# Mixture-of-experts up projection of a small language model tower: row-stacked fp16 parts against two 64-row halves

## The chip, the core and the metric

The kernel runs on one core of a Trainium2 chip. A core has TensorE (PE; its weight loads are shown as PEld), VectorE (DVE), ScalarE (ACT), GpSimd (POOL) and the DMA queues issued from SyncE (SP). The metric is the device time of one execution in microseconds; of several runs, the median. All five engines run their own instruction stream and meet only at semaphores.

## What is computed

Tokens of 64 sequences of 128 positions go through an embedding stage, a state-space mixer and a mixture-of-experts layer. Only the last one is touched. Cut to what matters:

```python
D, H, E, K = (64, 256, 8, 2)
gate_scores = jnp.einsum('bsd,ed->bse', x, Wg) + bg          # x: layernormed, 64 features
topk_scores, topk_idx = jax.lax.top_k(gate_scores, K)
topk_probs = jax.nn.softmax(topk_scores, axis=-1)
combine = jnp.sum(topk_probs[..., None] * jax.nn.one_hot(topk_idx, E, dtype=x.dtype), axis=-2)
out = jnp.zeros_like(x)
for e in range(E):
    h = jax.nn.relu(jnp.einsum('bsd,hd->bsh', x, W1[e]) + b1[e])   # the up projection
    y = jnp.einsum('bsh,dh->bsd', h, W2[e]) + b2[e]                # the down projection
    out = out + combine[..., e:e + 1] * y
```

All eight experts are computed for every token; their hidden units, 8 x 256, are worked on as 16 chunks of 128. The input of the up projection has 64 features, and TensorE multiplies over up to 128 rows.

## The kernel before

**Precision by parts.** x (after its layernorm) and W1 are each split into a high fp16 part and a low fp16 part (the rest). Before, x is held transposed and twice: the tile `u2T` (128 x 512, fp16) has the 64 features' high part in rows 0-63 and their low part in rows 64-127. The weights `ew1_hi` and `ew1_lo` hold W1's high and low part, each of them twice, once in rows 0-63 and once in rows 64-127. So one matmul of 128 rows gives high x high plus low x high, and a second one adds high x low and low x low: two matmuls of 512 columns for a chunk. The gating does the same with `wg_hi` and `wg_lo`.

**Tiling and loops.** 64 sequences are 16 groups of 4, 512 token columns each. A first loop (`step`) makes the embedding, up to about 160 us. The second loop (`lstep`, index k from 0 to 18) is a software pipeline: in one step the mixer front works on group m = k, its back on o = k - 1, the mixture of experts on f = k - 2, and the output on r = k - 3. Steps 4 to 15 are a hardware loop; each engine has its own `lstep` with the same k. The up projection is live in 16 of these steps.

**Order on each engine.** The order is written out by hand, and an engine executes it strictly in order. On TensorE a step is: transposes of u2 (L1219), the mixer's projections (L1167, L1177), the gating (L1232), and then for n = 0 to 7 an up pair, chunks 2n and 2n + 1 (`up`, L1197), and the down products of the pair before (`down`, L1211), with other work between: after pair 0 `project_bc` (L1184), after pair 1 the transpose of `comb` (L1254), after pair 2 `project_z` (L1177), after pair 3 L1266, L1277 and L1287, after pair 6 the output products L1304. Last come `down(14)`, `down(15)` and the mixer's L1320.

**What the up projection waits for and who waits for it.** Even chunks go to PSUM bank 4, odd ones to bank 5 (`bank[4 + q % 2]`). `up(q)` waits until the relu of chunk q - 2 has emptied its bank (`hid_done`). The relus are dealt to two engines: `DVE_TURNS = [1, 3, 5, 7, 9]` (L907), all others on ACT (L637), so chunks 10 to 15 are all on ACT. A relu waits for `hid_ps`, which `up` raises at the last matmul of a chunk, and writes one of four `hid` buffers. `down(q)` waits for the relu of chunk q; its output is 64 rows of PSUM, the upper 64 for odd chunks, so the two chunks of a pair use different halves of TensorE's columns.

**DVE's part.** DVE fills u2T from PSUM (L960 copies all 128 rows to fp16, L962 subtracts in rows 64-127), then the gate scores, the top two, `comb`, relus in between, the mixer's exponents (L931) and mixing (L942), the expert sums `prod` (L917), and last u2 (L1052) and `yg` (L953), after which the next step's u2T copy follows. POOL makes powers (L545, L553, L564) and adds (L526, L534, L542).

**Setup.** `late_weights` prepares wg's parts, once, during the first loop.

Of the kernel before, what the change touches and what calls it, by code (L numbers as in the profile page):

```python
# [77 lines left out]
def build(nc, inp, out):  # L78
    with ExitStack() as ctx:
        def sb(name, shape, dt=F32):  # L80
            return ctx.enter_context(nc.sbuf_tensor(name, shape, dt))
# [34 lines left out]
        wg_hi = sb("wg_hi", [128, E], F16)  # L116
        wg_lo = sb("wg_lo", [128, E], F16)
# [65 lines left out]
        u2T = sb("u2T", [128, GT], F16)  # L183
# [522 lines left out]
        def _(dve):  # L706
# [73 lines left out]
            def late_weights():  # L780
# [7 lines left out]
                link(dve.tensor_copy(wg_hi[:, :], wg[:, :]))  # L788
                link(dve.tensor_tensor(wg_lo[:, :], wg[:, :], wg_hi[:, :], ALU.subtract))
# [109 lines left out]
            def lstep(k, slot):  # L899
# [56 lines left out]
                if live(f):  # L956
                    dve.wait_ge(u2T_ps, f + 1)
                    if after(f, 1):
                        dve.wait_ge(hid_ps, NQ * f)
                    dve.tensor_copy(u2T[:, :], bank[1][:, :]).then_inc(u2hi_ready, 1)  # L960
                    dve.wait_ge(u2hi_ready, f + 1)
                    dve.tensor_tensor(u2T[D:128, :], bank[1][D:128, :], u2T[D:128, :], ALU.subtract) \  # L962
                       .then_inc(u2lo_ready, 1)
# [104 lines left out]
        def _(pe):  # L1068
# [82 lines left out]
            def lstep(k, slot):  # L1151
# [36 lines left out]
                def up(q):  # L1188

                    if q == 0:  # L1190
                        pe.wait_ge(u2lo_ready, f + 1)
                    if q >= 2:
                        pe.wait_ge(*hid_done(q - 2, f))
                    elif after(f, 1):
                        pe.wait_ge(*hid_done(NQ + q - 2, f - 1))
                    for n, w_ in enumerate((ew1_hi, ew1_lo)):
                        ins = pe.matmul(bank[4 + q % 2][:, :], w_[:, half(q) * 128:(half(q) + 1) * 128], u2T[:, :],  # L1197
                                        start=(n == 0), stop=(n == 1))
                    ins.then_inc(hid_ps, 1)
# [25 lines left out]
                if live(f):  # L1225
# [4 lines left out]
                    for j in range(GB):  # L1230
                        for n, w_ in enumerate((wg_hi, wg_lo)):
                            ins = pe.matmul(bank[1][:, j * E:(j + 1) * E], u2T[:, j * T:(j + 1) * T], w_[:, :],  # L1232
                                            start=(n == 0), stop=(n == 1))
# [3 lines left out]
                for n in range(NQ // 2):  # L1237
                    if live(f):
                        up(2 * n)
                        up(2 * n + 1)  # L1240
# [120 lines left out]
```

## Time and profile before

| | |
|---|---|
| median of 3 runs | 635.63 us (632.92 to 636.61) |
| profiled execution, first to last instruction | 630.3 us |
| PE busy | 541.5 us, 86% |
| DVE busy | 514.9 us, 82% |
| ACT busy | 337.3 us, 54% |
| POOL busy | 302.9 us, 48% |
| granted TensorE clock over the span | 0.961 of full |
| matmuls of L1197 in the trace | 512 |

How to read it: the profile is one execution. Busy time of a matmul is modelled: those of L1197 show 0.38 us each, yet they start 0.22 us apart when nothing is in the way, because they run through the array one behind the other. So the distance of starts, not the mean duration, is what a matmul costs. "128*64" behind a PE operation means 128 rows and 64 columns of the array. A bracket at the end of a timeline row gives the engine's idle time just before it, and who ended it.

### The profile page before, as it was taken

The page shows a single profiled execution, that of the slowest core. Times are in us where ns is not written, and L with a number is a line of the kernel's source. Part 1 is how long each engine was busy: PE and PEld are TensorE (multiplying, and loading weights), DVE is VectorE, ACT ScalarE, POOL GpSimd, SP SyncE. Part 2 cuts the span into 40 slices and gives each one's busy share as a digit, 9 for nine tenths or more (in the row PEclk, how much of TensorE's full clock was granted, in tenths as well). Part 3 has the DMA queues.
Part 4 walks back from the last instruction along what each step waited for, and adds up shares of the span by engine and source line. Part 5 has one row for each costly group of instructions (what it writes and reads, how often), then busy time and mean ns, then how long its engine had stood idle before and what let it go on. Part 6 is the DMA issues. An engine that isn't in the chain of part 4 may idle for free.

```text
span 630.3 us, 12309 instructions
## 1 busy us (share of the span) xinstructions
PE 541.5 (86%) x3426; PEld 299.0 (47%) x3426; DVE 514.9 (82%) x1409; ACT 337.3 (54%) x606; POOL 302.9 (48%) x273
## 2 busy tenths in 40 slices
PE   0367776667999999999999999999999999997987
PEld 0145555445554545454545454554545454543424
DVE  1689988778798989898989888888989898989462
ACT  0356778754647464656554555465564646463332
POOL 2967875335162636353635344352626263536220
PEclk9998888667999999999999999999999999999999
DMA  5500000111042231404040404041413223120312
GB/s 116 116 1 2 0 2 2 71 68 67 24 117 58 87 76 68 114 31 134 8 134 8 134 8 134 9 133 27 118 48 100 66 76 98 45 68 9 69 38 56
DMA packets 28559, 40.01 MB, mean 63 GB/s; under 512 B 16691, under 2 KB 17654, under 8 KB 26358
## 3 DMA queue, kind: packets, MB, share of 16 engines
q1 hardware_dynamic: 21846, 37.86, 21.9%
q10 hardware_dynamic: 6688, 1.83, 1.8%
q8 instruction: 13, 0.21, 0.1%
q14 instruction: 12, 0.10, 0.1%
HBM read 37.20 MB, written 2.49 MB: 63 GB/s over the span
## 4 chain that ended last, share of the span: by engine, by line
PE 56%; DVE 18%; issue 12%; POOL 6%; ACT 4%; DVEq 1%; DMA 1%; SPq 0%; POOLq 0%; ACTq 0%
PE bank L1211 17%; PE bank L1197 13%; PE bank L1287 5%; PE bank L1320 4%; PE bank L1304 3%; PE bank L1266 2%; PE bank L1277 2%; DVE dec L931 2%; POOL inv L472 2%; PE bank L1167 2%; DVE u2T L960 2%; DVE hid L907 2%; DVE prod L917 2%; DVE topi L982 2%; PE bank L1219 1%
## 5 line engine op out<-in xcount | busy, mean ns | idle before, releaser
L637 ACT ACTIVATE hid<-bank,eb 128x512 f32<-128x512 f32 x176 | 115.2, 682 | 95.5 <-PE bank L1197 95.1
L1211 PE MATMUL bank<-hid,ew 128*64 128x512 f32 x512 | 136.5, 616 | 1.2 <-ACT hid L637 1.0
L1197 PE MATMUL bank<-u2T,ew_hi 128*128 128x512 f16 x256 | 97.7, 382 | 6.8 <-DVE hid L907 5.3
L526 POOL TENSOR_TENSOR dec<-dec,dskip_eye 128x512 f32<-128x512 f32 x64 | 80.5, 1270 | 37.6 <-DVE dec L942 37.6
L1197 PE MATMUL bank<-u2T,ew_lo 128*128 128x512 f16 x256 | 97.0, 379 | 0.0
L907 DVE TENSOR_SCALAR hid<-bank,eb 128x512 f32<-128x512 f32 x80 | 59.7, 747 | 33.7 <-PE bank L1197 33.7
L931 DVE SCALAR_TENSOR_TENSOR dec<-csb,cs,mask 128x128 f32<-128x128 f32 x256 | 82.1, 388 | 4.5 <-DVE score L968 4.2
L553 POOL TENSOR_TENSOR yrstd<-yvar,mhalf 128x4 f32<-128x4 f32 x16 | 16.3, 1018 | 129.3 <-DVE yvar L1022 129.3
L942 DVE SCALAR_TENSOR_TENSOR dec<-dec,dt,bank 128x128 f32<-128x128 f32 x256 | 69.8, 340 | 3.6 <-ACT dec L658 2.0
L1197 PEld LDWEIGHTS bank<-u2T,ew_hi 128*128 128x128 f16 x256 | 25.7, 100 | 68.2 <-ACT hid L637 37.7
L1211 PEld LDWEIGHTS bank<-hid,ew 128*64 128x64 f32 x512 | 28.8, 135 | 57.9 <-issue 46.9
L917 DVE SCALAR_TENSOR_TENSOR prod<-bank,eb,share 128x512 f32<-128x512 f32 x64 | 47.4, 744 | 8.1 <-DMA share<-share_dram 5.3
L645 ACT ACTIVATE xs<-bank 128x512 f32<-128x512 f32 x32 | 19.1, 598 | 62.8 <-PE bank L1167 62.8
L1320 PE MATMUL bank<-dec,xs 128*64 128x128 f32 x512 | 36.8, 289 | 9.2 <-POOL dec L526 9.2
L534 POOL TENSOR_TENSOR prod<-prod 128x512 f32<-128x512 f32 x30 | 42.9, 1430 | 1.4
L1167 PE MATMUL bank<-wc_hi,ut_parts 128*128 128x256 f16 x256 | 42.6, 290 | 0.0
L1320 PEld LDWEIGHTS bank<-dec,xs 128*64 128x64 f32 x512 | 34.4, 145 | 16.0 <-issue 9.0
L542 POOL TENSOR_TENSOR acc<-prod 128x512 f32<-128x512 f32 x15 | 19.0, 1268 | 43.8 <-DVE prod L917 43.8
L658 ACT ACTIVATE dec<-dec 128x512 f32<-128x512 f32 x64 | 35.0, 618 | 0.2
L1287 PE MATMUL bank<-wo,yg 128*128 128x128 f32 x256 | 34.1, 289 | 0.0
L1052 DVE TENSOR_TENSOR u<-h,rstd 128x512 f32<-128x512 f32 x16 | 25.5, 1593 | 9.2 <-POOL rstd L564 9.2
L1084 PE MATMUL bank<-wsc,shift_sb 97*128 97x512 f32 x32 | 22.3, 784 | 12.2 <-POOL wsc L485 11.9
(177 smaller groups left out, 1055.2 us busy)
## 6 DMA issues: line engine op xcount, KB each, us to landing
csb<-cs_dram SPq DMA_DIRECT2D x16, 1024.0 KB, 5.6
share<-share_dram SPq DMA_DIRECT2D x32, 512.0 KB, 5.9
out_tower<-res SPq DMA_DIRECT2D x16, 128.0 KB, 2.0
dec<-in_ew1T ACTq DMA_DIRECT2D x2, 512.0 KB, 9.1
prod<-in_convT SPq DMA_DIRECT2D x1, 768.0 KB, 12.5
ew<-in_ew2T ACTq DMA_DIRECT2D x1, 512.0 KB, 14.9
csb<-in_winT SPq DMA_DIRECT2D x2, 161.0 KB, 6.9
csb<-in_winT SPq DMA_DIRECT2D x1, 322.0 KB, 10.8
```

Of the source, the lines that this page charges most:

```text
L526: pool.tensor_tensor(dec[:, b], dec[:, b], dskip_eye[:, :, :], ALU.add).then_inc(skip_ready, 1)
L534: pool.tensor_tensor(prod[:, 0, :], prod[:, 0, :], prod[:, p, :], ALU.add) \
L637: act.activation(hid[:, q % 4, :], bank[4 + q % 2][:, :], ACT.Relu, bias=eb1[:, half(q):half(q) + 1]) \
L907: dve.tensor_scalar(hid[:, q % 4, :], bank[4 + q % 2][:, :], eb1[:, half(q):half(q) + 1], 0.0, ALU.add, ALU.max).then_inc(hid_dve, 1)
L917: dve.scalar_tensor_tensor(prod[:, p, :], down_bank(f + 2, p)[:, :], eb2[:, p:p + 1], share[:, p, :], ALU.add, ALU.mult).then_inc(prod_rea ...
L931: ins = dve.scalar_tensor_tensor(dec[:, b, i, :], csb[:, col, :], cs[:, bass.ds(m * (GB * NH) + col, 1)], mask[:, :], ALU.subtract, ALU.min)
L942: ins = dve.scalar_tensor_tensor(dec[:, b, i, :], dec[:, b, i, :], dt[:, bass.ds(m * (GB * NH) + (b * NH + i), 1)], bank[1][:, b * T:(b + ...
L1167: ins = pe.matmul(bank[2 * i][:, j * DI:(j + 1) * DI], u[:, seq, c0:c0 + T], w_[:, 0:DI], start=(n == 0), stop=(n == len(conv_parts) - 1))
L1197: ins = pe.matmul(bank[4 + q % 2][:, :], w_[:, half(q) * 128:(half(q) + 1) * 128], u2T[:, :], start=(n == 0), stop=(n == 1))
L1211: pe.matmul(down_bank(k, p)[e * D:(e + 1) * D, :], ew2[:, half(q), :], hid[:, q % 4, :], start=(j == 0), stop=(j == 1)).then_inc(down_done, 1)
L1287: ins = pe.matmul(bank[0][:, j * 2 * D:(j + 1) * 2 * D], yg[:, i, j * T:(j + 1) * T], wo[:, i].rearrange("p i d -> p (i d)"), start=(i == ...
L1320: ins = pe.matmul(bank[2 + i][hh * HD:(hh + 1) * HD, j * T:(j + 1) * T], xs[:, slot, j, 2 * i + hh, :], dec[:, j, 2 * i + hh, :], start=Tr ...
```

## The change

The high and the low part of x are two tiles now, `u2hi` and `u2lo`, both with all 128 rows filled (the 64 features twice). An up pair is no longer four matmuls of 128 rows but six of 64: the even chunk takes rows 0-63 of weights and input, the odd chunk rows 64-127. For each the three products high x high, high x low and low x high are made; low x low is left out. The six are interleaved, even and odd in turn, and the waits for both banks stand at the first product of each chunk. The gating keeps its matmuls of 128 rows: `wg_parts` has the high part of Wg in rows 0-63 and the low part in rows 64-127, and meets first `u2hi`, then `u2lo`.

```diff
-                link(dve.tensor_copy(wg_hi[:, :], wg[:, :]))
-                link(dve.tensor_tensor(wg_lo[:, :], wg[:, :], wg_hi[:, :], ALU.subtract))
+                link(dve.tensor_copy(wg_parts[:, :], wg[:, :]))
+                link(dve.tensor_tensor(wg_parts[D:128, :], wg[D:128, :], wg_parts[D:128, :], ALU.subtract))
...
-                    dve.tensor_copy(u2T[:, :], bank[1][:, :]).then_inc(u2hi_ready, 1)
+                    dve.tensor_copy(u2hi[:, :], bank[1][:, :]).then_inc(u2hi_ready, 1)
                     dve.wait_ge(u2hi_ready, f + 1)
-                    dve.tensor_tensor(u2T[D:128, :], bank[1][D:128, :], u2T[D:128, :], ALU.subtract) \
+                    dve.tensor_tensor(u2lo[:, :], bank[1][:, :], u2hi[:, :], ALU.subtract) \
                        .then_inc(u2lo_ready, 1)
...
-                def up(q):
-
-                    if q == 0:
+                def up_pair(q0):
+
+                    if q0 == 0:
                         pe.wait_ge(u2lo_ready, f + 1)
-                    if q >= 2:
-                        pe.wait_ge(*hid_done(q - 2, f))
-                    elif after(f, 1):
-                        pe.wait_ge(*hid_done(NQ + q - 2, f - 1))
-                    for n, w_ in enumerate((ew1_hi, ew1_lo)):
-                        ins = pe.matmul(bank[4 + q % 2][:, :], w_[:, half(q) * 128:(half(q) + 1) * 128], u2T[:, :],
-                                        start=(n == 0), stop=(n == 1))
-                    ins.then_inc(hid_ps, 1)
+                    for n, (w_, u_) in enumerate(((ew1_hi, u2hi), (ew1_hi, u2lo), (ew1_lo, u2hi))):
+                        for e in range(2):
+                            q, rows = q0 + e, slice(e * D, (e + 1) * D)
+                            if n == 0 and q0:
+                                pe.wait_ge(*hid_done(q - 2, f))
+                            elif n == 0 and after(f, 1):
+                                pe.wait_ge(*hid_done(NQ + q - 2, f - 1))
+                            ins = pe.matmul(bank[4 + e][:, :], w_[rows, half(q) * 128:(half(q) + 1) * 128],
+                                            u_[rows, :], start=(n == 0), stop=(n == 2))
+                            if n == 2:
+                                ins.then_inc(hid_ps, 1)
...
-                        for n, w_ in enumerate((wg_hi, wg_lo)):
-                            ins = pe.matmul(bank[1][:, j * E:(j + 1) * E], u2T[:, j * T:(j + 1) * T], w_[:, :],
+                        for n, u_ in enumerate((u2hi, u2lo)):
+                            ins = pe.matmul(bank[1][:, j * E:(j + 1) * E], u_[:, j * T:(j + 1) * T], wg_parts[:, :],
...
-                        up(2 * n)
-                        up(2 * n + 1)
+                        up_pair(2 * n)
```

## Rows read from the trace of the kernel before

**Rows 1.** The page: busy time by engine, chain by engine and by line

```profile
PE 541.5 (86%) x3426; PEld 299.0 (47%) x3426; DVE 514.9 (82%) x1409; ACT 337.3 (54%) x606; POOL 302.9 (48%) x273
...
PE 56%; DVE 18%; issue 12%; POOL 6%; ACT 4%; DVEq 1%; DMA 1%; SPq 0%; POOLq 0%; ACTq 0%
PE bank L1211 17%; PE bank L1197 13%; PE bank L1287 5%; PE bank L1320 4%; PE bank L1304 3%; PE bank L1266 2%; PE bank L1277 2%; DVE dec L931 2%; POOL inv L472 2%; PE bank L1167 2%; DVE u2T L960 2%; DVE hid L907 2%; DVE prod L917 2%; DVE topi L982 2%; PE bank L1219 1%
```

**Rows 2.** Stretches of one period: length; busy PE, PEld, DVE, ACT, POOL; clock; DMA

```profile
397.25:427.10 29.85, 28.82 (x188) 15.18 (x187) 26.35 (x75) 16.66 (x25) 14.07 (x12) 1.00 0.28 75
427.10:456.95 29.85, 28.71 (x188) 15.12 (x187) 26.34 (x75) 16.66 (x25) 14.07 (x12) 1.00 0.28 75
```

**Rows 3.** Chain of waits in order of time: start us, us, what

```profile
405.80 0.20 DVE comb L1006
...
406.04 0.60 PE bank L1254 x4
...
427.09 0.70 DVE u2T L960
```

**Rows 4.** Timeline of PE, one period: start us, us, line, operation, rows*columns, shapes

```profile
403.64 0.39 PE L1197 MATMUL bank<-u2T,ew_hi 128*128 128x512 f16 x1 [0.21 <-DVE hid L907]
...
406.04 0.60 PE L1254 MATMUL bank<-ident,comb 128*8 128x128 f32 x4 [0.79 <-DVE comb L1006]
406.48 0.38 PE L1197 MATMUL bank<-u2T,ew_hi 128*128 128x512 f16 x1
...
408.90 0.38 PE L1197 MATMUL bank<-u2T,ew_hi 128*128 128x512 f16 x1
...
412.86 2.03 PE L1287 MATMUL bank<-wo,yg 128*128 128x128 f32 x16
414.73 0.38 PE L1197 MATMUL bank<-u2T,ew_hi 128*128 128x512 f16 x1
...
415.38 0.38 PE L1197 MATMUL bank<-u2T,ew_lo 128*128 128x512 f16 x1
415.69 1.08 PE L1211 MATMUL bank<-hid,ew 128*64 128x512 f32 x4
416.70 0.39 PE L1197 MATMUL bank<-u2T,ew_hi 128*128 128x512 f16 x1
416.92 0.38 PE L1197 MATMUL bank<-u2T,ew_lo 128*128 128x512 f16 x1
...
418.68 0.39 PE L1197 MATMUL bank<-u2T,ew_hi 128*128 128x512 f16 x1
...
421.59 0.38 PE L1197 MATMUL bank<-u2T,ew_hi 128*128 128x512 f16 x1
...
424.32 2.05 PE L1320 MATMUL bank<-dec,xs 128*64 128x128 f32 x32
```

**Rows 5.** Timeline of DVE, same period

```profile
397.97 0.69 DVE L962 TENSOR_TENSOR u2T<-bank,u2T 64x512 f16<-64x512 f32 x1
...
405.97 0.75 DVE L907 TENSOR_SCALAR hid<-bank,eb 128x512 f32<-128x512 f32 x1
...
415.79 0.75 DVE L907 TENSOR_SCALAR hid<-bank,eb 128x512 f32<-128x512 f32 x1 [0.31 <-PE bank L1197]
...
423.78 1.64 DVE L1052 TENSOR_TENSOR u<-h,rstd 128x512 f32<-128x512 f32 x1 [0.59 <-POOL rstd L564]
```

**Rows 6.** Timeline of ACT, same period: the relus of chunks 10, 11 and 14, 15

```profile
417.34 1.27 ACT L637 ACTIVATE hid<-bank,eb 128x512 f32<-128x512 f32 x2 [1.29 <-PE bank L1197]
...
422.23 1.27 ACT L637 ACTIVATE hid<-bank,eb 128x512 f32<-128x512 f32 x2 [1.64 <-PE bank L1197]
```

**Rows 7.** Timeline of PE, 412.00 to 412.05: the last matmul of L1266 by itself

```profile
411.75 0.27 PE L1266 MATMUL bank<-cT,bT 64*128 64x128 f32 x1
411.95 0.27 PE L1277 MATMUL bank<-ones_col,ysum 128*128 128x1 f32 x1
```

**Rows 8.** Timeline of PEld, 406.75 to 406.80: the weight load of chunk 5

```profile
406.77 0.10 PEld L1197 LDWEIGHTS bank<-u2T,ew_hi 128*128 128x128 f16 x1 [0.19 <-DVE hid L907]
```

More of the change, by code:

```diff
@@ L115, in build @@
         wg = sb("wg", [128, E])
-        wg_hi = sb("wg_hi", [128, E], F16)
-        wg_lo = sb("wg_lo", [128, E], F16)
+        wg_parts = sb("wg_parts", [128, E], F16)
         bg = sb("bg", [128, E])
@@ L182, in build @@
         u2 = sb("u2", [128, GB, 2, D])
-        u2T = sb("u2T", [128, GT], F16)
+        u2hi = sb("u2hi", [128, GT], F16)
+        u2lo = sb("u2lo", [128, GT], F16)
         score = sb("score", [128, GB, E])
```

## Prediction

> **What bounds the kernel now.** I read the page first. TensorE (PE) is busy 86% of 630.3 us and holds 56% of the chain that ended last, VectorE (DVE) 18%; the up products (line 1197) are 13% of that chain and the down products (L1211) 17% [rows 1]. Next I read the table by stretches, because a share over the whole span says nothing of one step. The layer loop runs with a period of exactly 29.85 us, and in it PE is busy 28.8 us, DVE 26.35, ScalarE (ACT) 16.7 [rows 2]. There are 16 steps with an up projection; 13 of them (all but the first and the last two) repeat this period.
>
> Then the chain of waits in order of time, for one period. It has two halves. From the copy into u2T (397.25) to `comb` (405.80) it runs on DVE, and PE waits 0.79 us in front of line 1254 [rows 3, 4]. From line 1254 at 406.04 it runs on PE without a hole: up pairs 2 to 7, down pairs, L1266, L1277, L1287, L1304, then L1320 and L1219, after which DVE copies the next u2T at 427.09 [rows 3]. So PE time matters in the second half only, 21.05 us, and six of the eight up pairs lie there. Two things run close beside it. DVE has work almost without a hole from the relu of chunk 9 (415.79) to the next u2T copy; the longest wait in it is 0.59 us, for GpSimd (POOL) [rows 5]. And from chunk 10 on every relu is ACT's: two in a row take 1.27 us, so relu(15) ends at 422.23 + 1.27 = 423.50 [rows 6]; `down(15)` cannot begin before that, and L1320 follows it in the same columns.
>
> **The change, part by part.** *Matmuls.* Before, a pair is four matmuls of 128 rows, 0.216 us apart (414.73 to 415.38 is three spacings), so 0.86 us [rows 4]. After, it is six of 64 rows, three on rows 0-63 and three on rows 64-127. No row of the trace shows two row halves at work together. What it does show are two column halves: L1211, four passes of 512 columns in one down pair, takes 1.01 us from 415.69 to 416.70, and 32 instructions of 128 columns in L1320 take the 2.05 us in which L1287, on all columns, does 16 [rows 4]. Column halves overlap nearly in full. From this nearest row I take three slots of 0.216 = 0.65 us, 0.21 less per pair. The other end is no overlap: six slots, 1.29 us.
>
> *Changes of tile shape.* PE leaves the 64-row matmuls of L1266 with the last one at 411.75; its columns take 0.11 (L1287: 16 in 1.87 us), so it could go on at 411.86, but L1277 starts at 411.95: 0.09 lost [rows 4, 7]. The same 0.09 to 0.10 stands at every change to and from the 64-column form (415.38 + 0.216 = 415.60, next start 415.69) [rows 4]. The Trainium skill ("TensorEngine Tiling (Array Packing)", Key Properties) says that changing the tiling mode, not merely the tile, drains the engine. By that rule, the trace agrees, and it speaks against this change: the up pairs become a shape of their own. In the code they come before pairs 0, 1, 3, 4 and 7, where 128x128 work stands now, before pair 2, and after pair 0. Pairs 5 and 6 stand between down pairs and pay already. I take 0.10 each; the ends are 0 and 0.20.
>
> *Order.* `up_pair` goes even, odd, even, odd, even, odd, and the odd chunk's first product waits for relu(q-2) of the odd chunk. What stands behind that wait on PE: the even chunk's second and third product, and then the down pair. Also the even chunk is ready only with its third slot, 0.43 us after the pair's start, where before it was the second, 0.22 after it; ACT's relu of it starts that much later.
>
> *One period, by hand.* Relu(3) starts on DVE at 405.97 and PE's load behind it at 406.77, so a relu there is seen after 0.80, 0.05 past its end [rows 5, 8]. Pair 2: the even chunk at 406.48, the odd one held to 406.77, end 406.77 + 0.65 = 407.42; before 406.48 + 0.86 = 407.34. +0.08. Pair 3: 408.90 + 0.08 + 0.10 = 409.08, end 409.73, before 409.76. -0.03. Pair 4: 414.73 - 0.03 + 0.10 = 414.80, end 415.45, before 415.59. -0.14. Relu(9) moves to 415.65 and is seen at 416.45. Pair 5: 416.70 - 0.14 = 416.56, end 417.21, which is 0.36 earlier; but chunk 10 is ready with the product at 416.99 instead of 416.92, so relu(10) moves from 417.34 to 417.41 and relu(11) ends at 417.41 + 1.27 = 418.68, seen 418.73 [rows 4, 6]. Pair 6 could start at 418.68 - 0.36 = 418.32, its odd half waits to 418.73, end 419.38; before 419.55. -0.17: ACT has taken back the rest. Pair 7: 421.59 - 0.17 + 0.10 = 421.52; chunk 14 is ready with the product at 421.95 instead of 421.81, so relu(14), relu(15), `down(15)`, L1320, L1219 and the u2T copy all move by **+0.14 us**.
>
> The first half of the period absorbs its share: pair 0 has 0.1 more in front and 0.21 less in itself; pair 1 waits for relu(1) before its odd half (the load now starts 403.64, after which two matmuls stand; three slots then, end +0.21) and that lies in the 0.79 us of idle before L1254 [rows 4].
>
> *The rest.* The gating makes the same number of matmuls. The subtraction of u2T runs on 128 partitions instead of 64; both write 512 elements to a partition, and the copy of the same size on 128 partitions (L960) takes 0.70 us where the subtraction takes 0.69 [rows 3, 5]; nothing. The setup makes the same instructions, hidden behind the first loop. No DMA is added or moved.
>
> Sum: 13 x 0.14 = +1.8 us. The first step and the last two I price at zero, between -0.2 and +0.2 each. The profiled span of 630.3 us lies 5.3 us under the median of 635.63; nothing of the change lies outside the span, so I add the difference to the median: **637.4 us**. Two runs of this kernel can be told apart by about 0.5% (3.2 us).
>
> **The rivals.** (a) *A change of shape costs nothing*, since the row halves may differ from what L1266 shows. The same schedule: relu(3) still holds pair 2 (+0.08), pair 3 ends at -0.13, pair 4 at -0.35, chunk 10 comes 0.13 earlier, pair 6 ends at -0.36, chunk 14 is ready at -0.36 + 0.22 = -0.14. 13 x -0.14 = -1.9: 633.7 us. The 0.09 us of L1266 speak against it.
> (b) *PE alone sets the time*: eight pairs x 0.216 = 1.73 less, seven changes of shape 0.70 more, 1.03 x 16 = 16.5 less: 619.1 us. The 96% of PE in the period speaks for it; that 0.79 us of idle covers the first half, and ACT's 1.27 us pairs, speak against it.
> (c) *The loads of a 64-row tile are slow* (the slower side). Before, a load of 128 columns shows 0.10 us [rows 8], and after a drain it exposes no more than 0.01 of that (416.70 to 416.92) [rows 4]. If it exposed 0.10 more wherever a pair begins after a drain or a wait: pair 2 +0.18, pair 3 +0.07, pair 4 +0.06, pair 5 starts at +0.16, chunk 10 +0.37, pair 6 +0.23, pair 7 starts at +0.43, chunk 14 +0.65. 16 x 0.65 = +10.4: 646.0 us. Each 0.01 exposed is worth 0.05 a step, so with the forecast's own +0.14 the kernel is over 0.5% slower from about 0.01 on. L1266, fp32, gives no answer for fp16.
> (d) *The halves overlap only in part*: with slots of 0.28 us the pair is 0.84, the even chunk is ready 0.34 later than before instead of 0.21, relu(11) pushes pair 6, and chunk 14 comes to about +1.2. 16 x 1.2 = +19: 655 us. The Trainium skill ("TensorE: Matmul & The Clock Gate", Measured speedup vs the span model) gives 3.07x for four row tiles, a slot of 4/3.07 = 1.3 of the ideal one; an estimate from that page is 0.28 us, which would give this case; L1320's full rate speaks against it, and no run here shows it for rows.
> (e) *No overlap, one row half after the other*: the change does not do what it says. Pair 2 ends +0.51, each later pair adds 0.43, pairs 3, 4 and 7 also 0.10, chunk 14 comes at +2.53 + 0.65 = +3.2. 16 x 3.2 = +51: 687 us.
>
> **How the numbers follow.** Forecast 0.50, (a) 0.20, (b) 0.06, (c) 0.11, (d) 0.07, (e) 0.06. The forecast's own bounds, a change of shape from 0 to 0.20 and the step's hand-worked waits, are 633 to 642. Over 0.5% slower: 0.12 of the forecast's 0.50 and all of (c), (d), (e): 0.36. Over 0.5% faster: 0.04 of the forecast, half of (a), all of (b): 0.20. Same: 0.44. For 8 in 10 the range takes the forecast, most of (a) and (c): 632.5 to 646.5.
>
> **What would show it.** In the changed profile: even and odd products of a pair starting within 0.02 us of each other and 0.216 apart by number, so a pair of 0.65 (against (d), (e)); 0.09 to 0.10 between the end of L1287's columns and pair 4 (against (a)); a period of 29.9 to 30.1 us; less PE busy time with more idle before L1254 and, new, before the odd chunk of pairs 2 and 6, released by DVE's and ACT's relu; ACT's last two relus ending about 0.14 later after L1304's start than now. The prediction is wrong if DVE or the relus do not set pair 6 and the end of the step, so that the period falls under 29.6, or if a pair is longer than 0.7.

## The result, and the profile after

| | kernel before | changed kernel |
|---|---|---|
| median | 634.96 us (630.91 to 636.73, 20 runs) | 637.25 us (635.05 to 639.20, 20 runs) |
| ratio | 1 | 1.0038, 95% interval 1.0022 to 1.0053 |
| profiled execution | 630.3 us | 635.1 us |
| period of the layer loop | 29.85 us | 29.88 us |
| second half of it, transpose of `comb` to the next u2 copy | 21.05 us | 21.22 us |
| first half | 8.80 us | 8.66 us |
| step k = 16, copy to copy | 25.87 us | 26.84 us |
| from the copy of step k = 17 to the end | 28.17 us | 30.65 us |
| granted clock, mean of all runs with one recorded | 0.954 (82 runs on three occasions; 0.953, 0.955, 0.955) | 0.949 (20 runs) |

Forecast 637.4 us, measured 637.25: a little slower, within 0.5%. The sum came out right although two of its terms and the median that it started from did not, as the rest of this document shows.

The page of the changed kernel, lines that answer to [rows 1]: TensorE is busy 7 us longer, not shorter, and its share of the chain is 54% instead of 56%. Of the 7 us, 3.1 lie before the first u2 copy (99.3 against 96.2 us busy), 0.9 in the fourteen steps that follow it, and 3.0 in the last two steps with an up projection (45.6 against 42.6), where part of the time is at half clock. The up products by themselves show less, 181.2 us against 194.7. TensorE also counts as busy while the even chunk's matmul is in the array and the odd one still waits, so a wait inside a pair does not show as idle time.

```profile
span 635.1 us, 12821 instructions
...
PE 548.5 (86%) x3682; PEld 293.2 (46%) x3682; DVE 516.1 (81%) x1409; ACT 341.0 (54%) x606; POOL 302.6 (48%) x273
...
PE 54%; DVE 18%; issue 12%; POOL 7%; ACT 4%; DMA 3%; DVEq 1%; SPq 1%; POOLq 0%; ACTq 0%
```

Timeline of PE in one period of the changed kernel (start us, us, line; L1199 is the up product, L1214 down, L1256 the transpose of `comb`, L1289 and L1306 what were L1287 and L1304); it answers to [rows 4]:

```profile
407.05 0.60 PE L1256 MATMUL bank<-ident,comb 128*8 128x128 f32 x4 [0.58 <-DVE comb L1006]
407.59 0.58 PE L1199 MATMUL bank<-u2hi,ew_hi 64*128 64x512 f16 x2
...
410.09 0.39 PE L1199 MATMUL bank<-u2hi,ew_hi 64*128 64x512 f16 x2
...
415.81 0.39 PE L1199 MATMUL bank<-u2hi,ew_hi 64*128 64x512 f16 x2
416.04 0.38 PE L1199 MATMUL bank<-u2lo,ew_hi 64*128 64x512 f16 x2
416.25 0.38 PE L1199 MATMUL bank<-u2hi,ew_lo 64*128 64x512 f16 x2
416.56 1.08 PE L1214 MATMUL bank<-hid,ew 128*64 128x512 f32 x4
417.57 0.39 PE L1199 MATMUL bank<-u2hi,ew_hi 64*128 64x512 f16 x2
...
419.34 0.80 PE L1199 MATMUL bank<-u2hi,ew_hi 64*128 64x512 f16 x2
...
422.55 0.39 PE L1199 MATMUL bank<-u2hi,ew_hi 64*128 64x512 f16 x2
```

Each row of L1199 holds the even and the odd chunk's product. Pair 4 starts at 415.81, 416.04 and 416.25 and its down pair at 416.56: three slots, 0.65 us, plus 0.10 for the change of shape. A pair of row halves overlaps in full. Row 419.34 shows 0.80 us instead of 0.39: the odd product of pair 6 starts 0.41 later than the even one, held by relu(11). Row 407.59 shows the same of pair 2 with 0.58.

ACT's last two relus, TensorE's weight load for `down(15)`, and DVE's next u2 copy, of the same period:

```profile
423.40 1.27 ACT L637 ACTIVATE hid<-bank,eb 128x512 f32<-128x512 f32 x2 [1.74 <-PE bank L1199]
```

```profile
424.72 0.19 PEld L1214 LDWEIGHTS bank<-hid,ew 128*64 128x64 f32 x2 [0.37 <-ACT hid L637]
```

```profile
428.27 0.69 DVE L960 CAST u2hi<-bank 128x512 f16<-128x512 f32 x1
```

Relu(15) ends at 423.40 + 1.27 = 424.67, and the load for `down(15)` follows 0.05 us behind it: this wait is what carries the later relus into the end of the period.

Set against the start of the transpose of `comb`, the schedule worked and the trace are the same to 0.03 us:

| us after the transpose of `comb` | before | by hand | measured |
|---|---|---|---|
| pair 3 starts | 2.86 | 3.04 | 3.04 |
| pair 4 starts | 8.69 | 8.76 | 8.76 |
| pair 5 starts | 10.66 | 10.52 | 10.52 |
| pair 7 starts | 15.55 | 15.48 | 15.50 |
| relu(14) starts | 16.19 | 16.33 | 16.35 |
| next u2 copy | 21.05 | 21.19 | 21.22 |

### The profile page after: what moved, and what is told of

It is laid out like the page before. It is cut to its first block, busy times and chain, and to the rows that moved or that the text cites. A ratio compares the mean times of both kernels' runs of the same rounds, so it can differ in the third digit from the quotient of the medians.

```text
span 635.1 us, 12821 instructions
## 1 busy us (share of the span) xinstructions
PE 548.5 (86%) x3682; PEld 293.2 (46%) x3682; DVE 516.1 (81%) x1409; ACT 341.0 (54%) x606; POOL 302.6 (48%) x273
## 4 chain that ended last, share of the span: by engine, by line
PE 54%; DVE 18%; issue 12%; POOL 7%; ACT 4%; DMA 3%; DVEq 1%; SPq 1%; POOLq 0%; ACTq 0%
PE bank L1214 17%; PE bank L1199 12%; PE bank L1322 5%; PE bank L1289 4%; PE bank L1306 3%; PE bank L1268 2%; DMA share<-share_dram 2%; PE bank L1279 2%; DVE dec L931 2%; DVE prod L917 2%; PE bank L1167 2%; POOL inv L472 2%; DVE u2hi L960 2%; DVE hid L907 2%; PE bank L1256 2%
## 5 line engine op out<-in xcount | busy, mean ns | idle before, releaser
L1214 PE MATMUL bank<-hid,ew 128*64 128x512 f32 x512 | 144.7, 623 | 2.4 <-DVE prod L917 2.4
L1199 PE MATMUL bank<-u2hi,ew_hi 64*128 64x512 f16 x256 | 64.2, 387 | 8.9 <-DVE hid L907 6.4
L1214 PEld LDWEIGHTS bank<-hid,ew 128*64 128x64 f32 x512 | 28.9, 136 | 66.6 <-issue 41.4
L1199 PE MATMUL bank<-u2lo,ew_hi 64*128 64x512 f16 x256 | 58.5, 380 | 0.0
L1199 PE MATMUL bank<-u2hi,ew_lo 64*128 64x512 f16 x256 | 58.5, 380 | 0.0
L1322 PE MATMUL bank<-dec,xs 128*64 128x128 f32 x512 | 42.6, 292 | 9.2 <-POOL dec L526 9.2
L1199 PEld LDWEIGHTS bank<-u2hi,ew_hi 64*128 64x128 f16 x256 | 16.4, 93 | 70.6 <-ACT hid L637 43.0
L1289 PE MATMUL bank<-wo,yg 128*128 128x128 f32 x256 | 33.8, 287 | 0.0
```

Of the source, the lines that this page charges most:

```text
L1199: ins = pe.matmul(bank[4 + e][:, :], w_[rows, half(q) * 128:(half(q) + 1) * 128], u_[rows, :], start=(n == 0), stop=(n == 2))
L1214: pe.matmul(down_bank(k, p)[e * D:(e + 1) * D, :], ew2[:, half(q), :], hid[:, q % 4, :], start=(j == 0), stop=(j == 1)).then_inc(down_done, 1)
L1289: ins = pe.matmul(bank[0][:, j * 2 * D:(j + 1) * 2 * D], yg[:, i, j * T:(j + 1) * T], wo[:, i].rearrange("p i d -> p (i d)"), start=(i == ...
L1322: ins = pe.matmul(bank[2 + i][hh * HD:(hh + 1) * HD, j * T:(j + 1) * T], xs[:, slot, j, 2 * i + hh, :], dec[:, j, 2 * i + hh, :], start=Tr ...
```

## The experiments

Two theories stood for the whole. The first: in the steady steps the change of shape, the third slot and ScalarE's relus give back what TensorE saves, and the remainder comes from elsewhere. The profile added a rival to the forecast itself: the difference lies in the last two steps with an up projection, where TensorE's granted clock falls to half. Ratios below are to the kernel before, run on the same chip in turn. Periods are the distance of DVE's u2 copies in the steady steps. "At half" is twice one minus the mean granted clock, times the span, averaged over a kernel's runs. It is a sum over the whole run, and most of it lies in the first loop, which the change hardly touches: in the profile of the kernel before, the clock is 0.86 over the first 158.91 us, which makes about 44 us at half, of about 50 in all. So the column says where a kernel stands in the mean, and the profiles say where in the run.

| kernel | period | ratio (95% interval) | at half, us |
|---|---|---|---|
| before | 29.85 | 1 | 59.2, 56.9, 56.4 (three occasions; 29, 35, 18 runs) |
| changed | 29.88 | 1.0038 (1.0022 to 1.0053) | 64.3 |
| d1 two full tiles, matmuls of 128 rows | 29.71 | 0.9965 (0.9940 to 0.9991) | 55.0 |
| f1 five matmuls in one gap, changed kernel | 29.88 | 1.0030 (1.0004 to 1.0057) | 64.5 |
| g1 gap, kernel before | 29.85 | 1.0042 (1.0019 to 1.0066) | 64.1 |
| f2 all gaps filled, changed kernel | 29.88 | 0.9975 (0.9947 to 1.0002) | 51.4 |
| b1 all gaps filled, kernel before | 29.85 | 0.9963 (0.9940 to 0.9987) | 50.4 |
| z1 z ahead of pair 2, changed kernel | 29.57 | 0.9995 (0.9970 to 1.0020) | 67.7 |
| z2 z ahead of pair 2, kernel before | 29.85 | 1.0013 (0.9983 to 1.0043) | 56.5 |
| p1 two products | 29.34 | 0.9932 (0.9907 to 0.9958) | 65.4 |
| d3 = d1 filled | 29.71 | 0.9944 (0.9917 to 0.9971) | 57.5 |
| c2 = z1 filled | 29.57 | 0.9906 (0.9878 to 0.9934) | 51.5 |

### Where the first half became shorter: d1, d2

The first half was to stay as it was; it lost 0.14 us. Before, L962 starts 0.72 us ahead of the next instruction; in the changed kernel 0.61. DVE of the kernel before, then of the changed one:

```profile
427.82 0.69 DVE L962 TENSOR_TENSOR u2T<-bank,u2T 64x512 f16<-64x512 f32 x1
428.54 0.75 DVE L917 SCALAR_TENSOR_TENSOR prod<-bank,eb,share 128x512 f32<-128x512 f32 x1
```

```profile
398.38 0.69 DVE L960 CAST u2hi<-bank 128x512 f16<-128x512 f32 x1
399.11 0.69 DVE L962 TENSOR_TENSOR u2lo<-bank,u2hi 128x512 f16<-128x512 f32 x1
399.72 0.74 DVE L917 SCALAR_TENSOR_TENSOR prod<-bank,eb,share 128x512 f32<-128x512 f32 x1
```

d1 has the change's tiles without its up pairs (its setup stacks the up weights, high part in rows 0-63, low part in rows 64-127):

```diff
-                    dve.tensor_tensor(u2T[D:128, :], bank[1][D:128, :], u2T[D:128, :], ALU.subtract) \
+                    dve.tensor_tensor(u2lo[:, :], bank[1][:, :], u2hi[:, :], ALU.subtract) \
...
-                    for n, w_ in enumerate((ew1_hi, ew1_lo)):
-                        ins = pe.matmul(bank[4 + q % 2][:, :], w_[:, half(q) * 128:(half(q) + 1) * 128], u2T[:, :],
+                    for n, u_ in enumerate((u2hi, u2lo)):
+                        ins = pe.matmul(bank[4 + q % 2][:, :], ew1_parts[:, half(q) * 128:(half(q) + 1) * 128], u_[:, :],
```

> The kernel before, with the change's tiles but without its up pairs: u2hi and u2lo are two full tiles, the up weights are stacked (high part in rows 0-63, low part in rows 64-127), and each chunk is still two matmuls of 128 rows, now with the same weights and first u2hi, then u2lo. In the changed kernel the first half of the period, from the u2 copy to the transpose of comb, is 8.67 us instead of 8.80, and VectorE's subtraction is followed by the next instruction 0.61 us after its start instead of 0.73. Theory 1: that 0.12 us belongs to the subtraction and comes with the two tiles. Then this kernel has a first half of 8.68, a period of 29.72 to 29.74 against 29.85, and 13 to 14 x 0.12 = 1.6 us less in all (ratio 0.9975). Theory 2: the first half is shorter because the up pairs are. Then first half and period stay at 8.80 and 29.85 and the ratio is 1.000.

Measured: first half 8.66 us, period 29.71, ratio 0.9965 (0.9940 to 0.9991). Theory 1 holds: the gain comes with the two tiles and not with the up pairs. Of the 0.14 us the subtraction's distance to the next start gives 0.11 to 0.12; the rest was not traced.

d2 changes the output of the subtraction alone:

```diff
-                    dve.tensor_tensor(u2T[D:128, :], bank[1][D:128, :], u2T[D:128, :], ALU.subtract) \
+                    dve.tensor_tensor(u2low[D:128, :], bank[1][D:128, :], u2T[D:128, :], ALU.subtract) \
```

> The kernel before with one operand changed: the subtraction of 64 rows writes another tile (rows 64-127 of it) instead of the tile that it reads. The low part of x is left out of the result by this, as the matmuls still read u2T, which now holds the high part twice; everything else runs as before. It tells which property shortens the subtraction. If it is writing to another tile than the one read: start to next start 0.61 us, period 29.73. If it is the number of partitions (128 against 64): 0.73 us and 29.85 as before.

Measured, one run: period 29.85, and 0.73 us from start to start:

```profile
400.99 0.69 DVE L963 TENSOR_TENSOR u2low<-bank,u2T 64x512 f16<-64x512 f32 x1
401.72 0.75 DVE L918 SCALAR_TENSOR_TENSOR prod<-bank,eb,share 128x512 f32<-128x512 f32 x1
```

So writing another tile is not what shortens it. What is left of the differences is the extent, rows 64-127 against rows 0-127; that was concluded and not run by itself. Whether the number of rows or the first of them counts was not tried.

### Where the total became longer: f1, g1, f2, b1

Stretches of the last two steps with an up projection (length; busy PE, PEld, DVE, ACT, POOL; granted clock; DMA), first the changed kernel, then the kernel before:

```profile
577.58:604.42 26.84, 21.95 (x128) 8.43 (x128) 15.92 (x42) 8.88 (x13) 8.94 (x8) 0.94 0.20 46
...
609.80:613.20 3.40, 3.40 (x13) 0.76 (x12) 1.19 (x4) 0.78 (x2) 0.00 (x0) 0.56 0.03 5
```

```profile
576.23:602.09 25.86, 21.17 (x112) 8.87 (x112) 15.79 (x42) 8.76 (x13) 8.94 (x8) 1.00 0.23 50
...
607.40:610.80 3.40, 3.40 (x17) 1.05 (x16) 2.05 (x7) 1.16 (x2) 0.00 (x0) 1.00 0.03 5
```

From 609.80 to 613.20 the changed kernel was granted 0.56 of full speed on the mean: it ran nearly all of it at 1.2 GHz instead of 2.4. What TensorE did before:

```profile
607.77 0.39 PE L1199 MATMUL bank<-u2hi,ew_hi 64*128 64x512 f16 x1 [0.78 <-ACT hid L637]
609.12 0.39 PE L1199 MATMUL bank<-u2hi,ew_hi 64*128 64x512 f16 x1 [0.96 <-DVE hid L907]
...
610.27 1.97 PE L1214 MATMUL bank<-hid,ew 128*64 128x512 f32 x4
612.18 0.89 PE L1256 MATMUL bank<-ident,comb 128*8 128x128 f32 x4
```

The kernel before in the same place:

```profile
605.15 0.39 PE L1197 MATMUL bank<-u2T,ew_hi 128*128 128x512 f16 x1 [0.35 <-ACT hid L637]
606.92 0.39 PE L1197 MATMUL bank<-u2T,ew_hi 128*128 128x512 f16 x1 [1.16 <-DVE hid L907]
```

In the changed kernel there is a single 64-row matmul in 1.35 us, where the kernel before has two of 128 rows in 1.77, and 0.78 us of idle ahead of it instead of 0.35. The two idles add up to 1.74 us instead of 1.51. The difference is small: from the u2 copy on TensorE is busy 2.18 of 5.38 us in the changed kernel and 2.32 of 5.31 in the kernel before. Then the down pair, start to next start, takes 1.91 us instead of 1.01. In the steady steps the mixer's projections stand in these places, and the clock stays at full. The Trainium skill ("TensorE: Matmul & The Clock Gate", What's actually happening) says that a hardware block sets the clock by how busy the engine has been; by that rule, the trace agrees. Whether the longer idle, the fewer matmuls or their half-used rows count here, no run separates.

f1 fills the gap before the odd chunk of pair 1 in the two steps (the matmuls stand just ahead of the even chunk's first product and write its bank, which that product then starts afresh):

```diff
+                            if n == 0 and q == 2 and (at(k, NG) or at(k, NG + 1)):
+                                for _ in range(FILLS):            # 5
+                                    pe.matmul(bank[4][:, :], w_[rows, half(q) * 128:(half(q) + 1) * 128],
+                                              u_[rows, :], start=True, stop=True)
```

> The changed kernel with five more matmuls in each of the last two steps that have an up projection: the first product of chunk 2 is made five times more, each time started afresh, in the time in which TensorE waits for the relu of chunk 1 (1.35 us). The result is the same. In the changed kernel's profile the granted clock falls to half twice in these steps (a down pair takes 1.91 us instead of 1.01), after TensorE had stood for 0.9 us and then 1.35 us; in the kernel before it stays at full there. Theory 1: the last two steps are 0.97 and 2.48 us longer because of the clock, and the clock falls because TensorE is left idle there. Then it stays at full with the fill, the two steps take 26.0 and 28.5 us instead of 26.84 and 30.65, and the ratio to the kernel before falls from 1.0038 to 1.000. Theory 2: these 3.4 us are scatter of one profile, the steady steps make the difference: ratio 1.0038 as before, or 1.004 with the five matmuls on the path.

Measured: a miss for theory 1 as put. In the one profile the last part took 28.0 us, as hoped, and step k = 16 fell to half once (26.67 us); but over 12 runs the mean granted clock was 0.949 as without the fill, and the ratio 1.0030. Five 64-row matmuls in this one gap do not keep the clock up reliably.

g1 is the reverse, a wait more in the kernel before:

```diff
+                    if q == 2 and (at(k, NG) or at(k, NG + 1)):
+                        pe.wait_ge(*hid_done(1, f))
```

> The kernel before with one more wait in each of the last two steps with an up projection: chunk 2 waits for the relu of chunk 1 as chunk 3 does, so that TensorE stands 0.9 + 1.35 us there and makes its two matmuls after it. It is the reverse of the fill. Theory 1 (clock): the granted clock falls to half in these steps as in the changed kernel; the wait itself costs 0.45 us in the last of them and nothing in the one before (0.72 us idle in front of the transpose of comb), a stretch at half clock another 0.8 to 1.7 us each: +2 to +3.5 us, ratio 1.003 to 1.0055. Theory 2 (the clock is not tied to this gap): +0.45 us, ratio 1.0007.

Measured: ratio 1.0042, that is +2.7 us for a wait priced at 0.45 by itself (an estimate from the two profiles, in the expectation), 64.1 us at half instead of 59.2. In its profile the clock falls in both steps; this stretch lies in the last one:

```profile
606.00:612.00 6.00, 4.81 (x13) 1.37 (x14) 2.91 (x15) 0.74 (x2) 0.94 (x1) 0.50 0.00 0
```

Theory 1 holds here: the same matmuls behind one longer stand in the first half of these steps are enough to make the kernel before as slow as the changed one.

f2 fills all idle places of the two steps with matmuls of 128 rows whose result nobody reads; in step k = 16 they also wait for `yg` (`yg_ready`), which is not shown below:

```diff
+                def keep_busy(n):
+                    if at(k, NG) or at(k, NG + 1):
+                        for _ in range(n):
+                            pe.matmul(bank[3][:, :], wz_hi[:, 0:128], ut_parts[:, 0:GB, PAD:PAD + T],
+                                      start=True, stop=True)
...
+                    keep_busy(6)          # behind the transposes of u2
...
+                            if n == 0 and q == 2:
+                                keep_busy(3)
+                            if n == 0 and q == 3:
+                                keep_busy(5)
```

> The changed kernel with work for TensorE in all of its idle places of the last two steps with an up projection: 128-row matmuls whose result nobody reads, six while it waits for the split of u2 (1.51 us idle), three while it waits for the relu of chunk 0 (0.78 us) and five for that of chunk 1 (1.35 us); the kernel's result is unchanged. The five 64-row matmuls of f1 left the first two places idle, and over 12 runs the mean granted clock stayed at 0.949 (64 us at half clock; the kernel before, 59 us over 29 runs). Theory 1: the changed kernel's lead on the wrong side comes from half clock in these two steps. Then the clock stays at full there, the mean granted clock rises to 0.955 or more, the steps take 25.9 and 28.4 us instead of 26.84 and 30.65, and the ratio falls to 0.998 to 1.001. Theory 2: the clock there is not what makes the difference; clock 0.949 and ratio 1.004 as before.

Measured: ratio 0.9975 (0.9947 to 1.0002), 51.4 us at half, and both steps at full clock:

```profile
575.33:601.33 26.00, 23.87 (x143) 9.72 (x144) 15.91 (x41) 8.88 (x13) 8.94 (x8) 1.00 0.20 48
...
606.70:610.10 3.40, 3.40 (x21) 0.87 (x18) 1.83 (x5) 1.96 (x3) 0.00 (x0) 1.00 0.02 4
```

The steps take 26.00 and 28.20 us instead of 26.84 and 30.65. Against the changed kernel the ratio falls by 0.0063, 4.0 us, for 14 unread matmuls in each of two steps; the two intervals do not meet. The profiled loop in the middle did not change (29.88).

b1 does the same to the kernel before (6, 1 and 5 matmuls, and the same wait):

```diff
+                    keep_busy(6)          # behind the transposes of u2
...
+                    if q == 2:
+                        keep_busy(1)
+                    if q == 3:
+                        keep_busy(5)
                     if q >= 2:
                         pe.wait_ge(*hid_done(q - 2, f))
```

> The kernel before with work for TensorE in its idle places of the last two steps with an up projection (six unread matmuls ahead of the split of u2, one ahead of chunk 2, five ahead of chunk 3); the result is unchanged. It is what the filled changed kernel (f2, ratio 0.9975) must be set against. In the profiles of the kernel before the clock stays at full in these steps, but its runs scatter (57 us at half clock on the mean of 35, standard deviation 7), and two near relatives of it (d1, z2) fell to half there. Theory 1 (half clock in the last steps strikes the kernel before in part of its runs, the changed one in nearly all): the mean granted clock rises to 0.959, and 5 to 6 us less at half clock at 0.45 us of time each give 2.5 us: ratio 0.995 to 0.997. So at an equal clock the changed kernel is 0 to 0.2% slower. Theory 2 (the kernel before never falls there): clock 0.955, ratio 1.000, and the changed kernel's steady steps would be faster than before.

Measured: ratio 0.9963 (0.9940 to 0.9987), 50.4 us at half instead of 56.4. So the kernel before probably falls to half there too, in part of its runs; its profile shows half clock only in its last 2 us, and its other runs have no profile. z2 (below), the kernel before but for one move that leaves its period alone, does it in its profile:

```profile
577.19:603.99 26.80, 23.84 (x112) 9.28 (x112) 15.79 (x42) 8.88 (x13) 8.94 (x8) 0.87 0.21 48
603.99:634.70 30.71, 24.15 (x116) 9.73 (x116) 12.33 (x36) 7.82 (x12) 2.28 (x2) 0.89 0.19 44
```

The last two steps together, in the one profile of each kernel: changed 57.48 us at a clock of 0.90, z2 57.53 at 0.88, the kernel before 54.03 at 0.98, f2 54.20 and b1 54.12, both at 1.00. At full clock, then, the changed kernel's last two steps are as long as the other's to 0.1 us, and the 3.45 us between the two profiles are the clock's or nearly so. For the medians this is less sharp. With both filled the two kernels stand at 0.9975 and 0.9963, 0.1% apart (0.8 us), which the intervals cannot tell from nothing. Of the 0.38%, about 0.26 would be the clock's; that is an estimate from the difference of two ratios with 0.25% of uncertainty each, which leaves room for anything from nothing to all of it.

### What gives back TensorE's gain in the steady steps: z1, z2, p1, r1

z1 moves `project_z(1)` from between pairs 2 and 3 to ahead of pair 2:

```diff
                         ins.then_inc(combT_ps, 1)
+                    if n == 1 and live(m):
+                        project_z(1)
-                    if n == 2 and live(m):
-                        project_z(1)
```

> The changed kernel with project_z(1) moved ahead of up pair 2, right behind the transpose of comb, where it stood between the down pair and up pair 3. By the schedule: z takes 0.43 us from 9.11 to 9.54 of the period, the change to the 64-row form 0.10, so pair 2 starts at 9.64 instead of 9.19 and its odd chunk, held to 9.40 by relu(3), no longer waits; it ends at 10.29 instead of 10.06. Then pair 3 follows the down pair at once, without z (0.43) and without a change of shape of its own (0.10), and starts at 11.38 instead of 11.70. All that follows moves by -0.32: period 29.56 instead of 29.88, 14 x -0.32 = -4.5 us on the changed kernel, ratio to the kernel before 0.997. A rival that puts changes of shape at nothing has -0.22 and 29.66; if the end of the step hangs on the relus of ScalarE and VectorE's own chain and not on what comes before chunk 9, the period stays 29.88.

Measured: period 29.57, a change of -0.31 where -0.32 was worked out. The timeline of PE shows why: pair 2 without a wait (0.39), and pair 3 at 407.07, 2.73 us after the transpose of `comb` instead of 3.04:

```profile
404.34 0.60 PE L1256 MATMUL bank<-ident,comb 128*8 128x128 f32 x4 [0.58 <-DVE comb L1006]
...
405.31 0.39 PE L1199 MATMUL bank<-u2hi,ew_hi 64*128 64x512 f16 x2
...
406.06 1.08 PE L1214 MATMUL bank<-hid,ew 128*64 128x512 f32 x4
407.07 0.39 PE L1199 MATMUL bank<-u2hi,ew_hi 64*128 64x512 f16 x2
```

The ratio, 0.9995 (0.9970 to 1.0020), has the expected 0.997 only at the very edge of its interval. With 67.7 us at half, the most in the table, the clock is where it may have gone; c2 below tests it.

z2 is the same move in the kernel before.

> The same move in the kernel before. There neither pair 2 waits for a relu nor do pairs 2 and 3 stand in a shape of their own, so the 0.43 us of z go from one place to the other: pair 2 at 9.67 instead of 9.24, pair 3 at 11.65 as it was. Period 29.85, ratio 1.000. If the same gain appears as in the changed kernel, it does not come from the wait and the change of shape but from z itself.

Measured: period 29.85, ratio 1.0013 (0.9983 to 1.0043). Nothing, as expected. The gain of z1 is that of a hidden wait and a saved change of shape, which only the changed kernel has. It shows the sum of two costs of the forecast, 0.21 for the wait and 0.10 for the change of shape, from the other side.

p1 leaves out the third product:

```diff
-                    for n, (w_, u_) in enumerate(((ew1_hi, u2hi), (ew1_hi, u2lo), (ew1_lo, u2hi))):
+                    for n, (w_, u_) in enumerate(((ew1_hi, u2hi), (ew1_hi, u2lo))):
```

> The changed kernel with two of the three products of each chunk: the product of the weights' low part with x's high part is left out of the result. A pair takes 0.43 us instead of 0.65, and the even chunk is ready 0.22 us after its start, as in the kernel before. It asks who takes the gain of a shorter pair. By the schedule: pair 4 starts 0.43 earlier, relu(9) on VectorE about 0.55, and from there VectorE works without a hole to the u2 copy, while the chain over ScalarE's last relus comes 1.3 earlier: VectorE ends last, period about 29.3 (-0.6), 14 x -0.6 = -8 us, ratio 0.99 to 0.992. If TensorE alone set the time: -1.3 to -1.7 a period, 28.2 to 28.6, ratio below 0.975. If ScalarE's relu pairs alone set it: no more than -0.2.

Measured: period 29.34, ratio 0.9932 (0.9907 to 0.9958), with 65.4 us at half. A third less of work in every pair, 1.3 us a period in the second half, moves the period by 0.54, as expected. But the reason is not only the one that was expected. DVE has two waits behind the relu of chunk 9: 0.59 us for POOL, and 0.47 for the DMA that brings `share`, the copy of `comb` that `prod` needs. The second stands in the way of `prod` in nearly every period of p1 (9.6 us, 14 times), and not once in the steady steps of the kernel before. From there DVE works on to the u2 copy, and TensorE's transposes (422.94) are done before DVE is free to copy (424.26). So what takes up the gain is first that transfer, which hangs on `comb` and not on the up pairs, and then DVE. DVE and PE of p1:

```profile
413.83 0.75 DVE L917 SCALAR_TENSOR_TENSOR prod<-bank,eb,share 128x512 f32<-128x512 f32 x1 [0.47 <-DMA share<-share_dram]
421.16 1.65 DVE L1052 TENSOR_TENSOR u<-h,rstd 128x512 f32<-128x512 f32 x1 [0.59 <-POOL rstd L564]
424.26 0.67 DVE L960 CAST u2hi<-bank 128x512 f16<-128x512 f32 x1
```

```profile
422.94 0.66 PE L1222 MATMUL bank<-ident,u 128*128 128x128 f32 x4
```

r1 makes the three products of the even chunk and then the three of the odd one:

```diff
-                    for n, (w_, u_) in enumerate(((ew1_hi, u2hi), (ew1_hi, u2lo), (ew1_lo, u2hi))):
-                        for e in range(2):
+                    for e in range(2):
+                        for n, (w_, u_) in enumerate(((ew1_hi, u2hi), (ew1_hi, u2lo), (ew1_lo, u2hi))):
```

> The changed kernel with the six products of a pair in another order: three of the even chunk, then three of the odd one. It measures what the overlap of the row halves rests on. If two matmuls overlap only when they stand next to each other in the queue and use different rows, just the even chunk's last and the odd chunk's first do: a pair takes five slots, 1.08 us instead of 0.65, and the period, with relu(9), pair 4 and the last pairs each later by the sum, 31.3 to 31.5 us: about 660 us in all. If TensorE can start the odd chunk's matmuls while the even chunk's are queued before them, the pair stays near 0.65 us and the period at 29.9.

Measured, one run: period 29.88 to 29.89 and 635.8 us. The order makes no difference to the period. Pair 4 and pair 6 of r1 on PE:

```profile
413.79 0.40 PE L1199 MATMUL bank<-u2hi,ew_hi 64*128 64x512 f16 x2
414.01 0.39 PE L1199 MATMUL bank<-u2lo,ew_hi 64*128 64x512 f16 x2
414.23 0.39 PE L1199 MATMUL bank<-u2hi,ew_lo 64*128 64x512 f16 x2
...
417.32 0.39 PE L1199 MATMUL bank<-u2hi,ew_hi 64*128 64x512 f16 x1
417.55 0.38 PE L1199 MATMUL bank<-u2lo,ew_hi 64*128 64x512 f16 x1
417.73 0.39 PE L1199 MATMUL bank<-u2hi,ew_hi 64*128 64x512 f16 x1
```

In pair 4 the odd chunk's first product starts with the even chunk's first, although two others are queued before it. In pair 6 the even chunk goes on (417.55) while the odd one waits for its relu until 417.73, so relu(12) starts 0.2 us earlier; the end of pair 6 and of the period do not move, because the odd chunk sets them. That also says which part of the forecast's "order" mattered: the third slot of pair 7 and the relus behind it, not the order of the queue.

### The two gains together: d3, c2

d3 is d1 with the matmuls of b1, c2 is z1 with those of f2; there is no other edit.

> The kernel of d1 (stacked up weights, u2hi and u2lo as full tiles, matmuls of 128 rows) with the same unread matmuls as b1. Period 29.71 as in d1; the clock stays at full in the last two steps. d1 had ratio 0.9965; with the half clock gone, the two gains add up: 0.992 to 0.994. If the fill gives nothing to this one: 0.9965.

Measured: 0.9944 (0.9917 to 0.9971), just outside the expected 0.992 to 0.994, with 57.5 us at half where d1 had 55.0. The intervals of d1 and d3 overlap for the most part, so here the fill has no effect that can be told from nothing, although its profile shows the last two steps at full. Why is open.

> The changed kernel with project_z(1) ahead of pair 2 (z1: period 29.57 instead of 29.88) and with the unread matmuls of f2 in the last two steps (f2: ratio 0.9975). z1 alone had ratio 0.9995, with 68 us at half clock. Together: period 29.57, mean granted clock 0.958 or more, 14 x 0.31 = 4.3 us (0.7%) under f2: ratio 0.990 to 0.992. If z1's small gain over all was not for the clock in the last steps but for something in the steady ones, it stays at 0.995 or above.

Measured: 629.35 us, ratio 0.9906 (0.9878 to 0.9934), 51.5 us at half, period 29.57. As expected, and the lowest ratio of all kernels here, from six runs. It lies 0.0069 (4.4 us) under f2, which has the same fill without the move, and 14 x 0.31 = 4.3 us were worked out. That fits with z1's gain being there all along and hidden by the clock in its last two steps, which took 58.05 us in z1's profile at a clock of 0.88, and 55.27 at 0.95 in c2's: the fill did not keep it at full everywhere.

## Why the prediction came out as it did

**The second half of the period: right.** The table above has its steps to 0.03 us. Overlap of the row halves in full (0.65 us a pair), 0.10 for a change of shape, the odd chunk's wait in pairs 2 and 6, the third slot ahead of relu(14), `down(15)` held by relu(15): each is seen in the trace. +0.14 was worked out, +0.17 measured. z1 and z2 confirm the wait and the change of shape, in their sum, by taking them away. p1 shows what stands close behind: DVE, as the prediction said, and the DMA of `share`, which it did not name.

**The subtraction, priced at nothing: wrong.** It was argued from durations, 0.69 against 0.70. What an instruction costs its engine is the distance to the next start, and that fell by 0.12 us (d1). d1 puts it at 0.35% (0.1 to 0.6) by itself, and it took the steady steps to +0.03 instead of +0.14: 13 x 0.03 = 0.4 us instead of 1.8.

**The last two steps, priced between -0.2 and +0.2: wrong.** They cost 0.97 and 2.48 us in the profiled run. The forecast treated the granted clock as given. The change takes work from TensorE just where it already stands idle, and the clock falls there (g1 brings it about in the kernel before, f2 takes it away). In the median it is less than in the one profile, by the estimate above about 1.7 us (0.26%), probably since the kernel before suffers it in part of its runs. The first step, priced like the last two, came out 0.24 us shorter in the profile (29.16 against 29.40).

**So** 637.4 was right by luck: its mechanism for the steady steps was right, but three errors cancelled. The median of 3 runs that it started from, 635.63, lies 0.67 us above that of 20 runs, 634.96; the steady steps had 1.4 us too much; and about 2 us were missing in the last steps. The medians differ by 2.3 us where 1.8 was forecast. The profiled spans differ by 4.8 us; 1.2 of them stand before the first u2 copy (158.91 against 160.11), where the change alters next to nothing and runs scatter: over the profiles of all fourteen kernels this copy comes between 157.0 and 160.4.

**The rivals.** (a) free changes of shape: no, 0.10 us. (b) TensorE alone: no, p1 passes on 0.54 of 1.3 us. (c) slow loads: no, 415.81 to 416.04 exposes 0.01. (d), (e): no, full overlap, in r1 whatever the order. The sign that was named for the forecast, a period of 29.9 to 30.1, was missed by 0.02, on account of the subtraction. Three more signs came out otherwise. TensorE's busy time in the period rose, 28.95 us against 28.82, because the waits lie inside pairs. Its idle ahead of the transpose of `comb` shrank, 0.58 against 0.79, because DVE's first half became shorter. And relu(15) ends 3.16 us after L1306 starts instead of 2.85 after L1304, that is 0.31 later, not 0.14: the schedule itself has pair 6 end 0.17 earlier, which the sign left out.

## What to carry to other kernels

Packing two 64-row matmuls into one array time shortens TensorE's work, but it pays twice: a pair's first result comes one slot later, and each change between row-halved and whole shapes costs 0.10 us here, so group work of one shape together. Work out who waits for the first result before counting what the engine saves. And look for places where the engine idles already: taking work from it there can cost its clock. A few unread matmuls in the gaps were worth 0.37% (b1), 0.63% (f2) and 0.89% (c2 against z1) here, and 0.21% that cannot be told from nothing in d3.

## What the runs showed of the hardware that was not expected

- A DVE subtraction of 512 fp32 elements to fp16 holds the engine 0.73 us for rows 64-127 (kernel before, d2) and 0.61 us for rows 0-127 (changed kernel, d1), at the same shown duration of 0.69.
- Matmuls on different row halves overlap although others of the same half stand between them in the queue (r1). The Trainium skill ("TensorE: Matmul & The Clock Gate", The mechanism) says that matmuls start and end in program order; here the odd chunk's first starts 0.2 us before the even chunk's second, which is ahead of it in the program. The measurement decides, and the "strictly in order" of the opening does not hold for two row halves either.
- A wait on the odd chunk does not stop the even chunk's matmuls when those are queued before it (r1), and does when they are queued behind (the changed kernel, 0.2 us in relu(12)).
- Half clock came and went in the last 57 us of a run of the changed kernel that was at full for 388 us before (1.00 from 190 to 577.58 us, 0.90 from there on), and the mean differed between runs of one kernel: the standard deviation of the time at half was 7 us for the kernel before and 3.5 for the changed one.
- A DMA came into the way of `prod` once the pairs were short enough: DVE's waits for `share` add up to 9.6 us in the middle of p1, 5.4 in c2 and 2.6 in z1, and to nothing in the kernel before.
